# The mixing stage of a token-mixing layer: its 32 sequences written out as straight code on four engines

## What was changed

The four calls of `pipeline` in the mixing stage become calls of `unrolled`, with the same lists of parts and the same four buffer ways. So all 37 steps of DVE (36 or 37 on the others) are written out, every count waited for is a constant, and a wait that is already met by construction for the first sequences is left out as it was in the straight steps. No operation on data is added, removed or reordered on any engine.

```diff
@@ gpsimd
-            pipeline(pool, B, [(2, value_features), (0, static_gate), (1, moments_in), (3, moments_out), (4, scale_heads)], 4)
+            unrolled(B, [(2, value_features), (0, static_gate), (1, moments_in), (3, moments_out), (4, scale_heads)], 4)
@@ vector
-            pipeline(dve, B, [(3, stats_out), (0, stats(SHORT)), (2, logits), (4, gate), (0, stats(VAL)), (1, features),
+            unrolled(B, [(3, stats_out), (0, stats(SHORT)), (2, logits), (4, gate), (0, stats(VAL)), (1, features),
                               (0, stats(LONG)), (2, weights), (4, gate_factor), (3, features2), (5, finish), (2, combine)], 4)
@@ scalar
-            pipeline(act, B, [(2, gelu), (0, absolute(LONG)), (5, take_of), (4, gelu2), (4, exp_gate), (2, exp_logits),
+            unrolled(B, [(2, gelu), (0, absolute(LONG)), (5, take_of), (4, gelu2), (4, exp_gate), (2, exp_logits),
                               (1, norms), (3, absolute2), (4, gate_root), (3, norms2), (0, absolute(SHORT)), (1, take_fe),
                               (0, absolute(VAL)), (3, take_fo)], 4)
@@ tensor
-            pipeline(pe, B, [(3, gate), (4, output), (0, turn_fe), (0, hidden), (2, turn_fo), (0, hidden_stats), (2, hidden2),
+            unrolled(B, [(3, gate), (4, output), (0, turn_fe), (0, hidden), (2, turn_fo), (0, hidden_stats), (2, hidden2),
                              (3, turn_of), (2, hidden2_stats), (0, logit)], 4)
```

## The program it belongs to

```python
def head_stats(x):
    mean = x.mean(-1)
    var = ((x - mean[..., None]) ** 2).mean(-1)
    am = jnp.abs(x).mean(-1)
    l2 = jnp.sqrt((x * x).sum(-1))
    return jnp.stack([mean, var, am, l2], -1).mean(2)
...
stats = jnp.concatenate([head_stats(t) for t in (local_short, local_long, delta_out, v_direct)], -1)
gate_in = jnp.concatenate([hidden_states, stats], -1)
logits = (jax.nn.gelu(gate_in @ Wg1 + bg1, approximate=False) @ Wg2 + bg2) / jax.nn.softplus(logit_temp)
p = jax.nn.softmax(logits, -1)
p = jnp.clip(p, PROB_FLOOR, None)
p = p / p.sum(-1, keepdims=True)
pw = p[:, :, None, :]
o = pw[..., 0:1] * local_short + pw[..., 1:2] * local_long + pw[..., 2:3] * delta_out + pw[..., 3:4] * v_direct
res_gate = jax.nn.sigmoid(hidden_states @ Wres + bres)
static = jax.nn.sigmoid(conv_res_logit)
o = o + (static[None, None, :] * res_gate)[..., None] * local_short
og_stats = jnp.concatenate([head_stats(o), head_stats(v_direct)], -1)
og_in = jnp.concatenate([hidden_states, og_stats], -1)
og = jax.nn.sigmoid(jax.nn.gelu(og_in @ Wog1 + bog1, approximate=False) @ Wog2 + bog2)
o = o * og[:, :, :, None]
o = rmsnorm(o, norm_w)
return o.reshape(B, L, -1) @ Wo
```

## Where the time went without the edit

| | before |
|---|---|
| time, median of 3 runs | 3746.7 us |
| time of the profiled execution | 3738.11 us |
| span of the profiled execution | 3736.5 us |
| instructions in it | 78698 |
| mean granted TensorE clock over the span | 0.935 |
| PE busy | 3268.0 us, 87% |
| DVE busy | 2914.6 us, 78% |
| ACT busy | 1910.0 us, 51% |
| POOL busy | 1514.9 us, 41% |
| 3217 to 3304 us: PE / DVE / ACT / POOL busy | 76.47 / 79.14 / 61.53 / 41.65 us of 87 |

### One profiled run, no edit

One profiled execution on the slowest core, in us unless ns is written; L12 is line 12 of the kernel. 1 busy time (PEld: TensorE's weight loads), 2 busy tenths in 40 slices (PEclk: granted clock), 3 DMA queues, 4 the chain that ended last, 5 costly groups with the idle time before them and its releaser, 6 DMA issues. The chain is left out here.

```text
span 3736.5 us, 78698 instructions
## 1 busy us (share of the span) xinstructions
PE 3268.0 (87%) x23650; PEld 2309.4 (62%) x23650; DVE 2914.6 (78%) x8029; ACT 1910.0 (51%) x4369; POOL 1514.9 (41%) x2110
## 2 busy tenths in 40 slices
PE   1699999999999989999984999599899939899898
PEld 0466666666666635454444999488788815556555
DVE  3688888888888858778865995499865659999996
ACT  1344444444444468888861443122232347677775
POOL 0344445444445456666640000323223225445443
PEclk9999999999999999999996999799899968888888
DMA  9211111111111136666667997676576555655652
GB/s 218 67 58 57 56 56 56 56 57 58 57 58 56 50 108 173 179 171 179 183 172 188 309 279 238 159 175 168 143 175 167 125 170 169 186 176 170 187 168 74
DMA packets 779047, 518.58 MB, mean 139 GB/s; under 512 B 399497, under 2 KB 730401, under 8 KB 775713
## 3 DMA queue, kind: packets, MB, share of 16 engines
q1 hardware_dynamic: 764432, 484.48, 48.5%
q0 software_dynamic: 9600, 29.37, 2.3%
q10 hardware_dynamic: 4752, 1.50, 0.2%
HBM read 308.93 MB, written 223.02 MB: 142 GB/s over the span
## 5 line engine op out<-in xcount | busy, mean ns | idle before, releaser
L635 PE MATMUL banks<-wgu,f_xT 128*128 128x352 f32 x2048 | 642.6, 467 | 27.2 <-ACT f_xT L579 23.6
L635 PEld LDWEIGHTS banks<-wgu,f_xT 128*128 128x128 f32 x2048 | 380.4, 191 | 251.9 <-issue 59.6
L947 PE MATMUL banks<-p_xT,wqkv 128*128 128x512 f32 x768 | 372.6, 608 | 44.7 <-DVE p_y L799 30.6
L653 PE MATMUL banks<-wd,f_hT 128*128 128x256 f32 (+1 forms) x1536 | 377.5, 387 | 2.6 <-ACT f_hT L603 2.6
L1170 PE MATMUL banks<-l_win,l_band 128*64 128x64 f32 x4096 | 301.8, 335 | 69.3 <-DMA l_band<-bands_d 48.3
L1170 PEld LDWEIGHTS banks<-l_win,l_band 128*64 128x64 f32 x4096 | 299.2, 168 | 71.9 <-issue 71.9
L653 PEld LDWEIGHTS banks<-wd,f_hT 128*128 128x128 f32 (+1 forms) x1536 | 280.7, 189 | 98.7 <-issue 42.4
L608 ACT COPY f_dn<-banks 128x256 f32<-128x256 f32 x128 | 47.8, 374 | 517.0 <-PE banks L653 517.0
L797 DVE SCALAR_TENSOR_TENSOR p_y<-banks,taps,p_y 128x511 f32<-128x511 f32 x320 | 238.9, 747 | 92.4 <-ACT p_y L871 86.7
L1150 ACT COPY l_loc<-banks 128x512 f32<-128x512 f32 x128 | 132.7, 1037 | 253.0 <-PE banks L1170 253.0
L495 POOL TENSOR_TENSOR f_rs<-f_rs,nhalf 128x1 f32<-128x1 f32 x128 | 75.5, 590 | 427.5 <-DVE f_rs L529 427.5
(11 more groups left out here) (240 smaller groups left out, 7667.0 us busy)
## 6 DMA issues: line engine op xcount, KB each, us to landing
loc_d<-l_loc SPq DMA_DIRECT2D x16, 2048.0 KB, 13.7
s_qk<-qkT_d SPq DMA_DIRECT2D x64, 512.0 KB, 6.7
m_X<-loc_d SPq DMA_DIRECT2D x64, 512.0 KB, 7.1
bands_d<-taps_d SPq DMA_DIRECT2D x4, 4096.0 KB, 38.4
f_x<-in_hidden_states SPq DMA_DIRECT2D x128, 128.0 KB, 2.1
xnT_d<-f_xT SPq DMA_DIRECT2D x128, 128.0 KB, 1.8
f_keep<-in_hidden_states SPq DMA_DIRECT2D x128, 128.0 KB, 2.0
acc_d<-f_dn POOLq DMA_DIRECT2D x128, 128.0 KB, 2.1
```

Source lines behind the costliest of these rows:

```text
L635: ins = t.matmul(psum[2 + 2 * m + half][:, 0:GH], xT[:, b, 2 + k, :], c["wgu"][:, k, at:at + GH], start=k == 0, stop=k == 1)
L653: ins = t.matmul(psum[1][:, 0:D], hT[0:w, b, k, :], c["wd"][0:w, k, :], start=k == 0, stop=k == 5)
L947: ins = t.matmul(banks[:, p % 2, :], c["wqkv"][:, k, i // 2, (i % 2) * P:(i % 2 + 1) * P], xT[:, b, k, :], start=k == 0, stop=k == 1)
```

## A guess before measuring

DVE was taken to bound the mixing loop: 16.1 us for jumps and 6 us for register work make 22 us, a little lost, so 3746.7 - 20 = 3727 us, 8 times in 10 between 3714 and 3744 us.

## On the chip

Faster: a run takes 0.51% less time than it did.

With the mixing stage written out on all four engines the kernel takes 3727.49 us (median of 20 runs, 3708.47 to 3750.23), the kernel before 3752.18 us in the same comparison (20 runs, 3735.27 to 3760.1). The ratio is 0.9949, with a 95% interval of 0.9935 to 0.9963: a gain of half a per cent, about 19 us. The two medians lie 24.7 us apart, more than the ratio says; the means of the 20 runs each, 3748.8 and 3729.4 us, are 19.4 us apart.

The account below looks back on a forecast made before the run.

Parts of the forecast that it names:

- VectorE sets the pace, and its stops are the price of the jump: Mixing loop: DVE (VectorE) sets the pace; five gaps before a round's first operation, 16.1 us in all, come from jumping back.
- 16.1 us for the jumps: Mixing loop on DVE: removing the five jumps back between six rounds gains the 16.1 us of gaps.
- 6 us for the register work, 0.25 us in each step: DVE's short pauses, where registers are computed for the next wait: removal gains about 0.25 us in 24 steps, 6 us.
- Some steps will be paced by TensorE, at a low granted clock: Mixing loop: in some steps PE (TensorE) takes over the pace at low clock, losing a little of the 22 us.
- the 22: Mixing loop: summed gain on DVE before losses, 16.1 us for jumps plus 6 us for register work, together 22 us.
- The slack forecast for TensorE: Mixing loop: PE waits 37.3 us for DVE's features, so about 15 us of slack are left after DVE's gain.
- Code loading as the way to the other side: Rival: fetching straight code stops DVE 1.2 us in each of 24 steps, 29 us; about 3754 us; slower by over 0.5%: 0.09.

## Looking back

### Why the prediction was right, and which of its terms were off

The cause of the measured gain is that VectorE, which sets the pace of the mixing stage, no longer stops at the jump back of its loop. In the trace before it stood five times before the first operation of a round, for 16.1 us, of 511.25 us for 24 steps; after, it never did, and the steps took 491.16 us. Written out on VectorE alone the kernel took 0.9953 of the time before (0.9932 to 0.9974), as good as 0.9949 (0.9935 to 0.9963) with all four engines; written out on the other three alone, 1.0002 (0.998 to 1.0025), and the stops were there again, 14.6 us. The forecast of 3727 us against 3727.49 us is closer than it deserves: it started from 3746.7 us, and the kernel before took 3752.18 us in the comparison. What can be compared is the gain, forecast at 20 us, measured as about 19 us by the ratio and as 20.1 us in the 24 steps.

Point by point:

- **VectorE sets the pace, and its stops are the price of the jump.** Right. With two jumps in place of five the stops were two, 8.0 us; after the one branch of each looping kernel that is not taken, and in the straight code, there was none. That the stop is a wait for code is read from times and from no label: in the trace before it ended 2.0 to 2.2 us after the start of a packet on an instruction queue, in all five cases, and it was short (1.34 us) only where that packet had started before VectorE ran dry.
- **16.1 us for the jumps.** Right as a sum; read as a price of each jump it is 3.5 to 4.25 us, or 1.24 to 1.34 us where the fetch is early.
- **6 us for the register work, 0.25 us in each step.** This term was mis-sized. The short pauses went from 10.3 us to 0.3 us, 10.0 us or 0.42 us in a step, so it was too small. But 6.1 us came back: 4.7 us in the first multiply of the mix (L1805), whose 96 operations took 47.0 us before and 51.7 us after, and 1.4 us in the gaps between operations that are too short for the rows of waits. The sum had no term for that. The 24 steps gained 20.1 us, which is 16.1 + 10.0 - 4.7 - 1.4 but for rounding, and leaves 4.0 us, 0.17 us in a step, beside the jumps. That the pauses are register work had been an assumption, and no run here had registers without a jump. The trace before bears it out in part: in 36 of the 48 pauses a register instruction of VectorE issues within the pause. The straight program has no register instruction in this stage, and one pause.
- **Some steps will be paced by TensorE, at a low granted clock, which costs 2 us of the 22.** This step failed. VectorE never waited for TensorE in the 24 steps, at a granted clock of 0.84. The slack forecast for TensorE, about 15 us, was measured as 14.9 us, and that is partly luck: with VectorE alone written out TensorE waited 31.5 us in steps of the same length, at a granted clock of 0.88. The multiply and the small gaps took 6.1 us where TensorE was to take 2, and the pauses gave 10.0 us where 6 were counted. The two misses nearly cancel, so the forecast gain of 20 us and the measured 19 to 20 us agree by luck in this part of the sum; the 16.1 us for the jumps was read from the trace and held.
- **Code loading as the way to the other side.** The rival had straight code stop VectorE for 1.2 us in each step. It did not come, and little more code was loaded than by the loops. Between 3200 and 3640 us the trace before has 59 packets on queue 14, the straight code 37 and 13 more on queue 8. That is 0.48 MB before and 0.30 + 0.21 = 0.51 MB after: queue 14 carried less, since the loops had loaded the start of each round again, as the packets at the jumps suggest, and queue 8 took it up. With VectorE alone written out the packets on queue 14 were 48, with the other three alone 49. The rows, before and then after (packets, MB, share):

```profile
q14 instruction: 59, 0.48, 0.3%
```

```profile
q14 instruction: 37, 0.30, 0.2%
q8 instruction: 13, 0.21, 0.2%
```

A stop in loading straight code would have shown as "issue" before some operation of VectorE; there is none in the 24 steps.

**How the 4.7 us came back.** POOL multiplies the finished sequence by its factor (L1692) right after VectorE has delivered it, and VectorE's L1805 starts somewhere in that time. The trace of the kernel before shows how much that matters. Without POOL's multiply, the four operations of L1805 take 1.66 us; started together with it, they take 3.04 us and end 0.3 us after it. POOL's four take 2.87 us then, and 2.32 us where VectorE is idle:

```profile
3049.25 1.66 DVE L1805 TENSOR_TENSOR m_o<-m_X,m_c 128x256 f32<-128x256 f32 x4
...
3085.43 2.87 POOL L1692 TENSOR_TENSOR m_of<-m_o,m_f 128x256 f32<-128x256 f32 x4 [6.56 <-DVE m_f L1844]
...
3085.54 3.04 DVE L1805 TENSOR_TENSOR m_o<-m_X,m_c 128x256 f32<-128x256 f32 x4
...
3716.67 2.32 POOL L1692 TENSOR_TENSOR m_of<-m_o,m_f 128x256 f32<-128x256 f32 x4 [9.14 <-DVE m_f L1844]
```

In a step of the loop L1805 begins 0.89 us before POOL's multiply ends (3190.54 us) and takes 1.86 us:

```profile
3188.01 2.53 POOL L1692 TENSOR_TENSOR m_of<-m_o,m_f 128x256 f32<-128x256 f32 x4 [6.82 <-DVE m_f L1844]
...
3189.65 1.86 DVE L1805 TENSOR_TENSOR m_o<-m_X,m_c 128x256 f32<-128x256 f32 x4
```

After the change the two short pauses of VectorE ahead of L1805 are gone, L1805 begins 1.19 us before POOL ends (3231.84 us), and it takes 2.17 us:

```profile
3229.34 2.50 POOL L1692 TENSOR_TENSOR m_of<-m_o,m_f 128x256 f32<-128x256 f32 x4 [6.47 <-DVE m_f L1844]
...
3229.45 1.29 DVE L1852 TENSOR_TENSOR m_res<-banks,m_acc 128x512 f32<-128x512 f32 x2
...
3230.65 2.17 DVE L1805 TENSOR_TENSOR m_o<-m_X,m_c 128x256 f32<-128x256 f32 x4
```

0.30 us more overlap, 0.31 us more time. It holds over all 24 steps: before, the overlap was 0.88 to 1.35 us and on average 1.00 us, and L1805's four operations took 1.97 us on average, longer wherever the overlap was longer; after, the averages are 1.20 and 2.16 us. The difference, 0.19 us in each of 24 steps, is the 4.7 us but for rounding. The Trainium skill, in "SBUF — State Buffer", section "SBUF: two separate sides", tells of a port pair that VectorE and GpSimd share as an exclusive lock, held for a whole instruction, when a VectorE operation has two inputs in SBUF, as L1805 has. By that page the trace agrees that the two engines hold each other up, but not that one waits for the whole of the other's instruction: one after the other the two fours would take 1.66 + 2.32 = 3.98 us, and both were through in 3.15 us (3085.43 to 3088.58); here the measurement decides. No run here moved POOL's multiply away, so that the overlap is the cause is argued from the times and not tested.

### What to carry to other kernels

Look for "issue" idle before the first operation of a loop body on the engine that sets the pace, and count it: that, and not the number of instructions, is what unrolling is worth. Written out on VectorE the kernel executed 337 instructions fewer and had the whole gain; written out on the other three it executed 969 fewer and had none. Unroll that engine alone, or give its loop more steps to a round; on engines with slack it changed nothing that could be measured. A pause taken out on the pacing engine moves everything behind it, so look at what it will then run beside, and expect to give part of a small gain back.

### What the runs showed of the hardware that was not expected

- Written out, the program loaded hardly more code than with its loops: 0.51 MB against 0.48 MB in 440 us. On queue 14 it was less, 37 packets against 59. Queue 8 is the other way: it had no packet in that stretch in the kernel before and 13 once all was straight. In all six traces it follows PE's program: 2 packets in the 24 steps where PE looped, 14 where it was written out. So it seems to be PE's, and by this count PE's loop of four steps did not have to be fetched again.
- Of the ten jumps back taken on VectorE with a body of 4 steps, seven cost 3.5 to 4.1 us and three 1.24 to 1.34 us, with nothing between. In the long ones the packet on queue 14 started 1.5 to 2.1 us after VectorE's last operation of the round had ended, in the short ones 0.7 us before. In all ten, and in the two jumps with a body of 8 steps, the stop ended 2.0 to 2.2 us after the packet's start. In the kernel before, the packet came 3.2 to 3.4 us after VectorE's branch in the four long ones and 1.0 us in the short one; why it comes early at times, no run here shows.
